# Nine routed tiles of a mixture-of-experts layer run among the work behind attention, with plain 4-byte down and output projections

**Profiler page.** The page is one execution under the profiler, slowest core; times in us unless marked ns, Lnnn a source line. Parts: engine busy times, 40 slices in busy tenths (PEclk is TensorE's granted clock), DMA queues, the critical chain, the costliest instruction groups (busy, mean ns, idle before and its releaser), DMA issues.

```text
span 525.6 us, 9844 instructions
## 1 busy us (share of the span) xinstructions
PE 461.9 (88%) x3202; PEld 261.0 (50%) x3202; DVE 312.2 (59%) x859; ACT 352.7 (67%) x548; POOL 185.6 (35%) x243
## 2 busy tenths in 40 slices
PE   1496999999999999999999997997797899999981
PEld 1484333233323333333334442466685799998871
DVE  6977336733395313743157676587976466666646
ACT  3246889998998989989987775754151355555520
POOL 3632012016678033671212034017065044444410
PEclk9969799999999999999999998999798799999996
DMA  7131105443892539623359703056125333444268
GB/s 205 32 80 46 27 19 162 119 98 102 198 341 65 116 93 304 199 78 82 100 152 360 297 22 101 2 125 178 39 82 161 82 111 113 124 128 124 82 217 293
DMA packets 61243, 69.09 MB, mean 131 GB/s; under 512 B 12259, under 2 KB 53443, under 8 KB 60579
## 3 DMA queue, kind: packets, MB, share of 16 engines
q1 hardware_dynamic: 57371, 58.21, 39.0%
q0 software_dynamic: 3408, 9.34, 5.0%
q10 hardware_dynamic: 416, 0.92, 0.7%
HBM read 32.68 MB, written 26.22 MB: 112 GB/s over the span
## 4 chain that ended last, share of the span: by engine, by line
PE 57%; DVE 15%; ACT 10%; issue 7%; DMA 3%; POOL 2%; SPq 2%; another core or an unknown queue 1%; ACTq 0%; DVEq 0%; POOLq 0%
PE ps L1640 17%; PE ps L1620 11%; ACT prob L823 10%; PE ps L1824 8%; PE ps L1843 4%; PE ps L1766 3%; PE ps L1676 2%; PE ps L1560 2%; PE ps L1847 2%; PE ps L1815 2%; PE ps L1833 2%; PE ps L1581 2%; DVE y_sb L1503 1%; DVE stats L1222 1%; PE ps L1649 1%
## 5 line engine op out<-in xcount | busy, mean ns | idle before, releaser
L823 ACT ACTIVATE prob<-ps 128x1024 f32<-128x1024 f32 (+3 forms) x320 | 259.2, 921 | 37.5 <-PE ps L1620 31.5
L1640 PE MATMUL ps<-prob,v_sb 128*32 128x512 f32 (+3 forms) x1280 | 151.7, 547 | 2.0 <-POOL prob L664 2.0
L1620 PE MATMUL ps<-qk 64*128 64x512 f32 (+3 forms) x640 | 118.8, 433 | 15.0 <-ACT prob L823 11.1
L664 POOL TENSOR_SCALAR_AFFINE_SELECT prob<-prob 128x512 f32<-128x512 f32 x64 | 46.5, 731 | 182.1 <-ACT prob L823 182.0
L1620 PEld LDWEIGHTS ps<-qk 64*128 64x128 f32 x640 | 52.7, 186 | 110.0 <-ACT prob L823 92.6
L759 POOL DMA_INDIRECT pair_out<-yo,xg x39 | 37.4, 959 | 59.0 <-DVE yo L1483 58.7
L1640 PEld LDWEIGHTS ps<-prob,v_sb 128*32 128x32 f32 x1280 | 25.3, 108 | 46.1 <-issue 32.1
L717 POOL DMA_INDIRECT rows_by_expert<-xs,slots x32 | 31.4, 981 | 26.4 <-ACT xs L838 9.2
L1134 DVE COPY o_sb<-ps 128x512 f32<-128x512 f32 x16 | 11.1, 691 | 47.7 <-PE ps L1640 47.7
L1766 PE MATMUL ps<-x2T,ws 128*128 128x512 f32 (+1 forms) x144 | 36.4, 402 | 0.0
L1824 PE MATMUL ps<-w,xt_hi 128*128 x156 | 33.0, 334 | 0.0
(11 more groups left out here) (199 smaller groups left out, 695.5 us busy)
## 6 DMA issues: line engine op xcount, KB each, us to landing
qk<-qT SPq DMA_DIRECT2D x138, 64.0 KB, 2.1
w_parts<-parts SPq DMA_DIRECT2D x16, 352.0 KB
w<-w_parts SPq DMA_DIRECT2D x2, 2816.0 KB, 14.4
xg<-rows_by_expert SPq DMA_DIRECT2D x39, 129.0 KB
yfin<-pair_out SPq DMA_DIRECT2D x8, 512.0 KB, 8.1
raw<-in_w SPq DMA_DIRECT2D x8, 352.0 KB
w_parts_d<-parts SPq DMA_DIRECT2D x16, 176.0 KB
w_parts<-w_parts_d SPq DMA_DIRECT2D x1, 2816.0 KB
```

The source lines that it names most:

```text
L664: nc.gpsimd.affine_select(out=t, in_=t, compare_op=ALU.is_ge, fill=0.0, base=0, pattern=[[0, HPG], [1, P]], channel_multiplier=-1).then_in ...
L823: nc.scalar.activation(prob[:, u % NPB, 2 * hf:2 * hf + 2, c0:CH], ps[:, b:b + 2, c0:CH], ACT.Exp, scale=SCALE).then_inc(exp_done, 1)
L1620: ins = M(ps[:, 2 * (n % NSB) + h, c0:CH], qk[rows, par, PAIRS, kt * P:(kt + 1) * P], qk[rows, par, hf, j * CH + c0:(j + 1) * CH], start=T ...
L1640: ins = M(ps[VW * h:VW * (h + 1), O_BANK, c0:CH], v_sb[:, kt, :], prob[:, u % NPB, h, c0:CH], start=(kt == 0), stop=(u == LAST_OF[j]), ski ...
```

**Starting point.**

| | us |
|---|---|
| time, median of 3 runs (lowest to highest) | 518.02 (518.02 to 518.49) |
| span of the profiled execution, the one time on record for it | 525.6 |
| TensorE busy (matmuls) | 461.9 |
| ScalarE busy | 352.7 |
| VectorE busy | 312.2 |
| GpSimd busy | 185.6 |

**Computes.**

```python
x = x + attn(layernorm(x), w_qkv, w_proj, q_gain)     # 16 query heads, 4 key/value heads, head size 16, causal
# attn ends with: y = softmax(scores) @ v;  rms_norm(y) @ ternary(w_proj).T   ("output projection")
xf = layernorm(x)                                     # 2048 x 256
scores = sigmoid(xf @ w_router)                       # 2048 x 8
top_vals, top_idx = top_k(scores, 2)
top_vals = top_vals / sum(top_vals)
for e in range(8):                                    # expert inner size 176
    he = silu(xf @ w1[e]) * (xf @ w3[e])
    out = out + combine[:, e:e + 1] * (he @ w2[e])
shared = silu(xf @ ws1) * (xf @ ws3) @ ws2            # inner size 352; "@ ws2" is the shared down projection
x = x + out + shared
```

**Patch.** The first two chunks give at least nine tiles that are full, whatever the routing. A new list, `list_early`, is made of these as soon as chunk 2 has its weights; they are fetched and run behind block 5 of the shared expert, with blocks 6 to 8 behind them. The choice, weights, placing and list of chunk 3 are put between VectorE's operations for these tiles. `list_tiles` then lists the other 30, without the rows already taken. The early tiles turn their rows into one PSUM bank instead of two. The output projection and the shared down projection take unsplit 4-byte operands (`yT`, `hid`, `ws2`, `wpT` in F32), so their splits on ScalarE, VectorE and GpSimd go. ScalarE makes the normalised rows of chunks 2 and 3. The order of steps between the shared blocks changes. More buffers hold fetched rows (`NXG` 11) and results (`NYO` 11).

```diff
-NYO = 4
+EARLY = 9
+NYO = 11
...
+CONSTS = 25
+NXG = 11
...
 AFTER = {
-    (2, 0): [("out", 0, 3), ("step", 4, 2)], (2, 1): [("step", 5, 2)], (2, 2): [("step", 6, 2), ("step", 0, 3)],
-    (3, 0): [("step", 1, 3)], (3, 2): [("step", 2, 3), ("step", 3, 3)], (4, 0): [("step", 7, 2)],
-    (5, 1): [("step", 4, 3), ("step", 5, 3)], (5, 2): [("step", 6, 3)], (6, 2): [("step", 7, 3)],
+    (0, 0): [("out", 0, 3)], (1, 0): [("step", 0, 3), ("step", 1, 3)], (2, 0): [("step", 4, 2), ("step", 5, 2)],
+    (3, 0): [("step", 2, 3)], (3, 1): [("step", 3, 3), ("step", 6, 2)],
+    (4, 2): [("step", 7, 2), ("step", 4, 3), ("step", 5, 3)], (5, 2): [("step", 6, 3)], (6, 0): [("step", 7, 3)],
 }
+TWO_BANKS = range(2, 12)
...
+COPY_ON_ACT = ((1, 0), (0, 2), (1, 3))
+HIGH_ON_ACT = (("step", 4, 2), ("step", 5, 2), ("step", 4, 3), ("step", 5, 3))
...
+            def gather(i):
...
+            sp.wait_ge(rows_ready, 1)
+            sp.wait_ge(h3_ready, 2 * SH)
+            for j in range(2):
+                sp.wait_ge(sent[j], 16 * 2 * TPC)
+            for i in range(EARLY):
+                gather(i)
+            sp.wait_ge(ends_ready, 1)
+            for e in range(E):
+                end = nc.sync.value_load(ends[0:1, e:e + 1], min_val=e * SEG, max_val=e * SEG + T)
+                sp.dma_start(rows_d[bass.ds(end, P), :], pads_d[e * P:(e + 1) * P, :]).then_inc(padded, 16)
+            sp.wait_ge(rows_ready, 2)
+            sp.wait_ge(padded, 16 * (2 + E))
+            for j in range(2, NC):
+                sp.wait_ge(sent[j], 16 * 2 * TPC)
+            for i in range(EARLY, TILES):
+                gather(i)
 
...
+                nc.scalar.copy(yT[:, n, :], ps[:, bank_of(use), :]).then_inc(y_copied if j == NC - 1 else x_free, 1)
+
+            def scale_x2(j):
+
+                act.wait_ge(x2_affine, j - 1)
+                if j == 2:
+                    act.wait_ge(sent[0], 16 * 2 * TPC)
+                for w, done in ((0, x2_ready), (1, copied_act)):
+                    for t in range(TPC):
+                        c = TPC * j + t
+                        ins = nc.scalar.activation(xs_of[j][:, w, t, 0:D], y_sb[:, c, :], ACT.Identity,
+                                                   bias=x_aff[:, 1, c:c + 1], scale=x_aff[:, 0, c:c + 1])
+                    ins.then_inc(done, 1)
...
+            copy_y(1, 3)
+            scale_x2(2)
             silu(2)
             high_part(4, 2)
             high_part(5, 2)
+            silu(3)
...
-            silu(3)
-            high_part(1, 3)
-            hidden_high(3)
+            scale_x2(3)
             silu(4)
-            silu(5)
-            second_copy(3)
             high_part(4, 3)
             high_part(5, 3)
-            hidden_high(4)
-            hidden_high(5)
+            silu(5)
             exp_logits(3)
-            silu(6)
...
+            def copy_y(n, j):
+
+                if (n, j) in COPY_ON_ACT:
+                    xuse["n"] += 1
+                    if j == NC - 1:
+                        dve.wait_ge(y_copied, 1)
+                        dve.sem_inc(x_free, 1)
+                    return
+                bank = next_bank()
+                link(V.tensor_copy(yT[:, n, :], ps[:, bank, :]))
+                dve.sem_inc(x_free, 1)
...
+            def affine_x2(j):
+
+                at = slice(TPC * j, TPC * (j + 1))
+                rs = rsqrt(TPC, mv[:, LN, 1], 1.0, LN_EPS)
+                V.tensor_copy(x_aff[:, 0, at], rs)
+                V.scalar_tensor_tensor(x_aff[:, 1, at], mv[:, LN, 0], -1.0, rs, ALU.mult, ALU.mult
+                                       ).then_inc(x2_affine, 1)
...
+            def list_early():
+
+                count, tiles, back = tl[:, 0], tl[:, 1], tl[:, 2]
+                wide = cmp_[:].rearrange("p a t e f -> p (a t e f)")
+                full = wide[:, 0:E * NT // 2].rearrange("p (e k) -> p e k", k=NT // 2)
+                link(V.tensor_tensor(count, reach[:], bases[:], ALU.subtract))
+                link(V.tensor_single_scalar(count, count, -float(P - 1), ALU.add))
+                link(V.tensor_tensor(full, count.unsqueeze(2).broadcast_to([P, E, NT // 2]),
+                                     levels[:, 0:NT // 2].unsqueeze(1).broadcast_to([P, E, NT // 2]), ALU.is_gt))
+                link(V.tensor_reduce(tiles, full, AX, ALU.add))
+                prefix = wide[:, 0:E * E].rearrange("p (e f) -> p e f", f=E)
+                V.tensor_scalar(back, tiles, -float(P), float(SEG), ALU.mult, ALU.add)
+                link(V.tensor_tensor(prefix, upto[:], tiles.unsqueeze(1).broadcast_to([P, E, E]), ALU.mult))
+                link(V.tensor_reduce(count, prefix, AX, ALU.add))
+                past = wide[:, 0:EARLY * E].rearrange("p (i e) -> p i e", e=E)
+                link(V.tensor_tensor(past, numbers[:, 0:EARLY].unsqueeze(2).broadcast_to([P, EARLY, E]),
+                                     count.unsqueeze(1).broadcast_to([P, EARLY, E]), ALU.is_ge))
+                link(V.tensor_reduce(te[:, 0, 0:EARLY], past, AX, ALU.add))
+                V.tensor_single_scalar(tile_e[:, 0:EARLY], te[:, 0, 0:EARLY], float(E - 1), ALU.min
+                                       ).then_inc(experts_ready, 1)
+                link(V.tensor_tensor(past, past, back.unsqueeze(1).broadcast_to([P, EARLY, E]), ALU.mult))
+                link(V.tensor_reduce(te[:, 1, 0:EARLY], past, AX, ALU.add))
+                link(V.tensor_tensor(te[:, 1, 0:EARLY], te[:, 1, 0:EARLY], levels[:, 0:EARLY], ALU.add))
+                V.tensor_copy(tile_r[:, 0:EARLY], te[:, 1, 0:EARLY]).then_inc(rows_ready, 1)
...
             add_residual(2, 2)
             weigh(1)
             add_residual(3, 2)
+            place(1)
+            copy_output(g, 3)
             row_stats(2, LN)
-            scale_x2(2)
-            copy_output(g, 3)
+            take_output(g, 3)
             hidden(0)
-            place(1)
+            affine_x2(2)
+            copy_y(0, 3)
             hidden(1)
-            hidden_low(0)
-            take_output(g, 3)
+            copy_y(1, 3)
             row_stats(3, RMS)
+            rms_scale(3)
             both_parts(4, 2)
             both_parts(5, 2)
-            rms_scale(3)
-            logits(2)
             hidden(2)
-            both_parts(0, 3)
-            choose(2)
-            both_parts(1, 3)
-            hidden(3)
-            weigh(2)
             add_residual(2, 3)
             add_residual(3, 3)
+            logits(2)
             row_stats(3, LN)
-            scale_x2(3)
+            hidden(3)
+            affine_x2(3)
+            choose(2)
+            take_shared(0)
+            weigh(2)
+            hidden(4)
+            list_early()
             place(2)
-            take_shared(0)
             both_parts(4, 3)
             both_parts(5, 3)
-            hidden(4)
             hidden(5)
-            hidden_low(4)
             logits(3)
-            choose(3)
-            weigh(3)
-            hidden_low(5)
-            place(3)
-            hidden(6)
-            hidden(7)
-            list_tiles()
-            take_shared(1)
-            hidden_low(6)
-            hidden_low(7)
-            hidden(8)
-            hidden_low(8)
-            assert X_LAST + len(ORDER) == xuse["base"] + xuse["n"]
...
             tile_low(0)
-            tile_low(1)
-            for i in range(TILES + 2):
+            for i in range(EARLY + 2):
+                if i + 1 < EARLY:
+                    tile_low(i + 1)
+                if i < EARLY:
+                    tile_hidden(i)
+                if i == 0:
+                    take_shared(1)
+                if 1 <= i <= EARLY:
+                    tile_hidden_low(i - 1)
+                if i >= 2:
+                    tile_out(i - 2)
+                if i == 1:
+                    choose(3)
+                if i == 2:
+                    weigh(3)
+                if i == 4:
+                    place(3)
+                if i == 6:
+                    list_tiles()
+            assert X_LAST + len(ORDER) == xuse["base"] + xuse["n"]
+            for n in range(2 * SH, FLAT_FIRST):
+                hidden(n)
+            tile_low(EARLY)
+            tile_low(EARLY + 1)
+            for i in range(EARLY, TILES + 2):
                 if i < TILES:
                     tile_hidden(i)
-                if i == 0:
+                if i == EARLY:
                     take_shared(NC - 2)
-                if 1 <= i <= TILES:
+                if EARLY + 1 <= i <= TILES:
                     tile_hidden_low(i - 1)
                 if i + 2 < TILES:
                     tile_low(i + 2)
-                if i >= 2:
...
                     for t in range(2 * (n - 2), 2 * (n - 2) + 2):
-                        i = 0
-                        for part in (yT_hi, yT_lo):
-                            for k in range(KD):
-                                o = (t % 2) * D
-                                ins = M(ps[:, bank, o:o + D], part[:, k, t * P:(t + 1) * P], wpT[:, k, :],
```

(137 more changed lines are left out.)

161 lines of the change are left out of this document (45 added, 116 removed).

**Outcome.** Run time went up by 2.3%.

| | before | after |
|---|---|---|
| time, median (lowest to highest) us | 518.25 (518.02 to 520.85) | 531.26 (530.09 to 531.96) |
| ratio, 95% interval | | 1.0234 (1.0203 to 1.0266): slower |
| profiled execution: its time, its span us | none on record, 525.6 | 530.09, 528.3 |
| PE, DVE, ACT, POOL busy us | 461.9, 312.2, 352.7, 185.6 | 467.3, 297.4, 351.8, 175.8 |

The change costs 12.1 us (0.0234 of 518.25), or 13.0 by the medians. A second profile of the unchanged kernel (first experiment) had a time of 516.87 and a span of 515.1 us. Durations of single instructions at full clock are the same in both; waits and positions are compared with the second one.

The account below looks back on a forecast made before the run. The prediction took TensorE, waiting on VectorE's routing chain between attention's end and the first routed tile, as the bound. Its terms, -10 - 4 + 4 + 2.5 + 5 = -2.5 us, gave 515.5 us, range 506 to 523.

Parts of the forecast that it names:

- -10: Between attention's end and the first routed tile: TensorE's three waits on VectorE's routing chain, 10.0 us together, would be gone.
- -4: After those waits, 400 to 420 us: about 4 us of TensorE's work lost to the lower clock would be regained.
- +4: Behind attention: plain products cost TensorE 1.7 us for an output projection plus 9 x 0.3 us for down steps.
- +2.5: Inside the last attention group: three dearer output projections, 5 us, of which half was counted.
- +5: Among the early tiles: about 10 us of VectorE's last-chunk work against 6 us of slack, stalling TensorE some 5 us.
- 6.5 us for all of them: Behind and inside attention: the whole extra cost of plain 4-byte products on TensorE, 4 plus 2.5 us.
- half the price: Inside the last attention group: of 5 us for three dearer projections, only half was counted as lengthening the time.
- Nine dearer down steps: Behind attention: nine shared down steps, each going from 1.7 to 2.0 us, counted as 9 x 0.3 us.
- The term that was put at nothing: Ahead of the early tiles: the sum gave no cost to new waits there, saying "if nothing else waited".
- strongest way to the other side: Early list behind VectorE's third-chunk work: first early tile late, stalls lower the clock, about 523 us; slower had chance 0.30.
- only a full stream brings 1.00: TensorE behind attention: the granted clock, 0.81 and 0.68 from 400 to 420 us, reaches 1.00 only with unbroken work.
- The three waits that the prediction named: TensorE waiting on VectorE's routing chain between attention's end and the first routed tile: 5.1, 3.0 and 1.9 us.

**Why the prediction was wrong.**

It forecast 515.5 us as the sum of -10 (TensorE's waits in front of the first tile go), -4 (their clock loss goes), +4 and +2.5 (plain products behind and inside attention) and +5 (VectorE's work for chunk 3 stalls the early tiles). The time is 531.26 us, slower by 12.1 by the ratio, so the sum of -2.5 was 14.6 us too low.

**The main cause of the longer time is the price of the plain 4-byte products.** With the two projections issued at the price of split products, and everything else as changed, the kernel took 522.91 us, 1.0085 of the time before instead of 1.0234: 7.7 us of the 12.1. The plain products put into the kernel before, with a wait of VectorE that they bring along, cost 5.1 us (523.66 us, ratio 1.0098). The price of one was read rightly (8 instructions of an output projection take 1.92 us, against 1.15 for 8 split ones), and the sum had 6.5 us for all of them, 1.2 too few.

One part of that term failed: inside attention half the price was counted. In the last head TensorE is the engine that attention waits for, and there the price was paid in full: from 250 to 345 us ScalarE's exponentials waited 16.4 us for TensorE in the changed kernel and 11.8 at the split price, 4.6 us less, while the three projections are 4.7 us dearer in themselves; TensorE waited 1.2 us for them in either. With plain products in the kernel before, the last values product of attention began at 346.1 and not at 340.6 us. In the changed kernel, where the splits on VectorE, ScalarE and GpSimd are gone too, it began at 345.1 us: in these traces freeing them gave 1.0 us of it back, and two traces of the same code up to there differ by 0.8. Nine dearer down steps were counted where twelve became plain, 0.9 us more. With both put right the sum would have about 10 us for the price, so some of it was hidden; where is not shown.

The Trainium skill says in "FP8 and Floating Point Precision", section "TensorE Precision Notes", that true FP32 goes through the array in four passes. The trace shows two instructions for each plain product and 1.92 / 4 = 0.48 us for 256 columns, against 1.15 / 8 = 0.144 for a split one, 3.3 times as much; it doesn't show what happens inside an instruction.

**The step that failed, and the larger miss, is that the waits and their clock loss would go, with only 5 us of stalls set against them.** That step made -9 us of the sum. Without the 7.7 us of the price, the times leave a loss of 4.4 us here: 13.4 of the 14.6 us. The old waits did go: in a second profile of the kernel before (span 515.1 us) all waits from 340 to 440 us were 9.7 us, close to the 10 that were counted. But 16.9 us of new ones came, where the sum had 5. Inside the early tiles the stalls are 3.6 + 3.1 = 6.7 us, near the forecast; the one of 3.6 us lies behind VectorE's list of the other 30 tiles, from 413.9 to 418.1 us. The term that was put at nothing is ahead of them: TensorE stands 1.9 us until VectorE has chosen the experts of chunk 2, and then 7.3 us at the second turn (transpose) of chunk 3's normalised rows, until VectorE has made the early list and placed chunk 2. Most of that time VectorE is at work; for 0.8 us it waits itself, for ScalarE, which first makes the normalised rows of chunk 3 (4.04 us, moved there by the change) and loads a table (1.28 us). The prediction named the late list only as its strongest way to the other side, with 523 us. So it was seen and not counted, and its time fell short by 8 us.

**Part of that wait was a question of order.** The 12 up products of block 5 needed nothing that was still missing, yet stood behind the waiting turn, and the early rows could be fetched only after them. With these products put first the changed kernel took 527.09 us, ratio 1.0176, 3.0 us less by the ratios. With this order and the split price together it took 520.59 us, 1.0028 (1.0002 to 1.0054), nearly the time before. So 10.7 of the 12.1 us are settled: 7.7 for the price, 3.0 for the order (1.4 to 4.6, from the two pairs of runs with and without it). The rest, and the fact that the early tiles win nothing even then, go with the waits that stay: with both put right TensorE still waits 15.4 us from 340 to 440 us, against 9.7 in the kernel before, 7.1 of them ahead of the early tiles. These were not taken away on the chip, so their share is argued from the trace and not shown. Nor was the change run without its early tiles, or with the normalised rows back on VectorE. `list_early` uses only the row counts of chunks 0 and 1, and these stand before 346.3 us, where the sends of chunk 1 begin; a kernel with the list put there was not tried. The early tiles turn their rows into one PSUM bank instead of two; this was not tried alone either, but the turns at 408.2 and 413.0 us, in front of which VectorE had no work for chunk 3, did not wait.

**The clock was not won back.** It was granted at 0.81 and 0.68 from 370 to 390 us, behind the waits of 1.9 and 7.3 us, and at 0.85 and 0.80 from 410 to 430, behind the stall of 3.6 us. Reckoned as busy time times the missing part of the clock, this is a loss of 5.9 us, against 4.0 in the second profile of the kernel before. A mean between 0.5 and 1 means that the stretch had both of the clock's levels (1.2 and 2.4 GHz). The 12 products of block 5 took 4.12 us there; 12 of the same kind took 2 x 1.39 = 2.78 us at full clock. The prediction also read from its rows that only a full stream brings 1.00; in that first profile the 10 us from 390 to 400 had 8.46 us of TensorE's work at 1.00. The Trainium skill tells of the loss in "TensorE: Matmul & The Clock Gate", section "HAM oscillation — how this bites in real kernels": a wait between groups of matmuls, there for a DMA, puts the array back to the low clock, and the next group begins cold. The trace agrees, with the 7.3 us of waiting, the clock of 0.68 behind it and the 4.12 us.

**The base was disturbed.** The profile that the sum was read from had a span of 525.6 us where the same kernel's second one had 515.1. The three waits that the prediction named were 10.0 us in it and 4.5 in the second; with all others from 340 to 440 us it is 12.5 against 9.7. So the forecast's 10 was near the whole only by luck, as it came from other waits; at 2.8 us this is a small part of the miss.

**What to carry to other kernels.**

Price a cheaper-looking form of a product on the engine that sets the end: with TensorE the one that attention's end waited for, the dearer products there were paid in full, although work was taken off the other engines, and all the dearer products together were 7.7 of the 12.1 us. When work is moved forward to fill waits, list what must be ready for it and which instruction stands in front of it in program order; here the fill waited 7.3 us for the same VectorE chain as the work it was to hide. Compare a profile's span with the timed runs before reading waits from it.

**What the runs showed that was not expected.**

Two profiles of one and the same kernel differ by 10.5 us in span. In the longer one ScalarE stands 3.95 us in attention, released by nothing that the profile can name; in the shorter one there is no such piece:

```profile
319.34 3.95 another core or an unknown queue
323.29 1.01 ACT prob L823
324.31 0.04 issue
324.35 0.79 PE ps L1620
325.14 1.86 PE ps L1640 x8
```

Behind it eight values products took 1.86 us instead of 1.00 elsewhere in the trace; the granted clock was 0.83 from 320 to 330 us, and 1.00 in the shorter profile. Two more such pieces, of 2.06 and 0.87 us, stand in the longer chain at 362.5 and 393.2 us. What caused them stays open.
